# Interaction features and a three-layer network on one core: twelve pair vectors instead of fourteen, joined comparisons, whole casts, other eviction order, and fewer pauses of GpSimd

### Which function is being tuned?

```python
e = jnp.stack([tbl_0[ids[:, 0]], ..., tbl_25[ids[:, 25]]], axis=1)
combined = jnp.concatenate([dense[:, None, :], e], axis=1)       # 512 x 27 x 128
inter = jnp.einsum('bfd,bgd->bfg', combined, combined)
iu, ju = jnp.triu_indices(27, k=1)                               # 351 pairs
h = jnp.concatenate([dense, inter[:, iu, ju], dense], axis=1)    # 607 columns
h = jnp.maximum(h @ W_top1 + b_top1, 0.0)                        # 512
h = jnp.maximum(h @ W_top2 + b_top2, 0.0)                        # 256
y = h @ W_top3                                                   # 1
```

### What does the change do?

Six things change.

**Pair vectors.** 12 vectors in place of 14, in three blocks of four in place of four blocks, all of 128 rows. The five pad slots of xT now repeat the dense vector and the first group of gathered features, and twelve vectors hold all pairs; plan_pairs finds which slot and vector hold which pair. ACT copies twelve columns of a unit, DVE lays twelve others over them, and then three single columns in a second instruction that waits for the first. The dense bank and each tile's first group are copied twice, once to their own slots and once to the repeated ones. The masks come from memory by a DMA, so POOL, DVE and the two memsets of the pads no longer make them.

**Joined comparisons.** DVE's three comparisons of a half become one instruction over 1536 elements, with both operands repeated by a step of zero.

**Whole casts.** From the second table on, the cast and the low part are one instruction each for 1024 elements; the cast waits for the whole one-hot product that used the buffer, not for half of it.

**Write order.** A group's eviction walks in the order of xT, four neighbouring elements at a time, and reads PSUM with a step of 128 elements. Evictions of one-hot tables and of the dense bank keep their order.

**Who empties.** DVE empties the first group of every tile, and of tiles 2 and 3 the third; before it emptied the second and fourth of tiles 2 and 3.

**Pauses.** For tiles 0 and 1 POOL pauses only behind the second and the fourth group.

```diff
+AGAIN = [0] + [1 + NOH + g for g in range(4)]
+SLOTS = FEATURES + len(AGAIN)
+VECTORS = 12
+SINGLES = FEATURES - 2 * VECTORS
+SINGLES_AT = 3
...
-BLOCKS = 4
+BLOCKS = 3
...
+SHORT_RUNS_FROM = 2
+def cast_pieces(i):
+    return HALVES if i == 0 else 1
...
     for i in range(NOH):
-        steps += front(i + 2) + [("onehot", i)] + rest(i + 2)
+        n = i + 2
+        if n < NOH:
+            steps += [("cast", n, 0), ("onehot", i), ("bcast", n), ("mark", n, 0), ("low", n, 0), ("mark", n, 1)]
+        else:
+            steps.append(("onehot", i))
...
-            if s[0] == "layer2" or (s[0] == "layer1" and s[2] == 1) or (s[0] == "group" and s[1] > 1 and s[2] % 2):
+            if s[0] == "layer2" or (s[0] == "layer1" and s[2] == 1):
+                emptied_by[s] = "vector"
+            if s[0] == "group" and (s[2] == 0 or (s[1] > 1 and s[2] == 2)):
                 emptied_by[s] = "vector"
...
-            sp.dma_start(wp[:, 0:full, :], w_pairs[:, 0:full, :]).then_inc(wp_loaded, 16)
-            sp.dma_start(wp[0:last, full:BLOCKS, :], w_pairs[0:last, full:BLOCKS, :]).then_inc(wp_loaded, 16)
+            sp.dma_start(overlaid[:], masks).then_inc(masks_loaded, 16)
+            sp.dma_start(wp[:], w_pairs).then_inc(wp_loaded, 16)
...
-                    pool.wait_ge(rows_in[t][g], 16 * (len(group) - 1))
+                    if t >= SHORT_RUNS_FROM or g % 2:
+                        pool.wait_ge(rows_in[t][g], 16 * (len(group) - 1))
...
             _, t, g = s
-            s0, n = 1 + NOH + GROUPS[g][0], len(GROUPS[g])
-            return (xT[:, t, :, :, s0:s0 + n].rearrange("p q j s -> p s j q"),
-                    src[:, 0:n * P].rearrange("p (s j q) -> p s j q", s=n, j=4))
+            n = len(GROUPS[g])
+            firsts = [1 + NOH + GROUPS[g][0]]
+            if firsts[0] in AGAIN:
+                firsts.append(FEATURES + AGAIN.index(firsts[0]))
+            for s0 in firsts:
+                yield (xT[:, t, :, :, s0:s0 + n],
+                       src[:, 0:n * P].rearrange("p (s j q) -> p q j s", s=n, j=4))
...
-                    dst, src = unit_columns(s, REACH, VECTORS)
+                    dst, src = unit_columns(s, slice(SINGLES, FEATURES, 2), slice(0, VECTORS))
                     nc.scalar.copy(dst, src).then_inc(base_copied, 1)
...
-                    for c in half_chunks(half)[0]:
-                        last = nc.vector.tensor_scalar(onehot[:, i % 2, c, :], bcast_bank(i, "vector"),
-                                                       row[:, c:c + 1], None, ALU.is_equal)
-                    last.then_inc(onehots_ready["vector"], 1)
+                    chunks = half_chunks(half)[0]
+                    c = slice(chunks[0], chunks[-1] + 1)
+                    nc.vector.tensor_tensor(
+                        onehot[:, i % 2, c, :],
+                        bcast_bank(i, "vector").unsqueeze(1).broadcast_to([P, len(chunks), BATCH]),
+                        row[:, c].unsqueeze(2).broadcast_to([P, len(chunks), BATCH]), ALU.is_equal
+                    ).then_inc(onehots_ready["vector"], 1)
...
-                    dst, src = unit_columns(s, 0, REACH)
-                    mask = overlaid[:].unsqueeze(1).unsqueeze(3).broadcast_to([P, 4, REACH, UNITS[u][1]])
-                    nc.vector.copy_predicated(dst, mask, src).then_inc(staged, 1)
+                    quads = UNITS[u][1]
+                    dst, src = unit_columns(s, slice(SINGLES + 1, FEATURES, 2), slice(0, VECTORS))
+                    nc.vector.copy_predicated(dst, overlay_mask(slice(0, VECTORS), quads), src).then_inc(odd_overlaid, 1)
+                    dve.wait_ge(odd_overlaid, n + 1)
+                    dst, src = unit_columns(s, slice(0, SINGLES), slice(SINGLES_AT, SINGLES_AT + SINGLES))
+                    nc.vector.copy_predicated(dst, overlay_mask(slice(VECTORS, VECTORS + SINGLES), quads), src
+                                              ).then_inc(staged, 1)
```

More of the change, by code:

```diff
@@ L17 @@
 from contextlib import ExitStack
+from itertools import combinations
 import numpy as np
@@ L64, with cast_number, vector_of, plan_pairs @@
 GATHER_TILES = 3
[L67 to L72, removed]
+SHORT_RUNS_FROM = 2
+def cast_pieces(i):
+    return HALVES if i == 0 else 1
+def cast_number(i, piece):
+    return sum(cast_pieces(k) for k in range(i)) + piece
+def vector_of(slot):
+    return SINGLES_AT + slot if slot < SINGLES else (slot - SINGLES) // 2
+def plan_pairs():
+    rows_of = [[f] + [FEATURES + n for n, g in enumerate(AGAIN) if g == f] for f in range(FEATURES)]
+    pair_at = {}
+    def place(pair, seen):
+        for a, b in (pair, pair[::-1]):
+            for r in rows_of[a]:
+                cell = (r, vector_of(b))
+                if cell in seen:
+                    continue
+                seen.add(cell)
+                if cell not in pair_at or place(pair_at[cell][0], seen):
+                    pair_at[cell] = (pair, b)
+                    return True
+        return False
+    for pair in combinations(range(FEATURES), 2):
+        assert place(pair, set())
+    return pair_at
+PAIR_AT = plan_pairs()
 def plan_steps():
@@ L135, in emptied, with build @@
     return sum(EMPTIED_BY[s] == engine for s in USES[:last_use + 1])
-def build(nc, dense, ids_cols, ids_rows, tables, w_pairs, w_dense_a, w_dense_b, b1, w2, b2, w3, out):
+def build(nc, dense, masks, ids_cols, ids_rows, tables, w_pairs, w_dense_a, w_dense_b, b1, w2, b2, w3, out):
     ctx = ExitStack()
@@ L404, in _ @@
                         nc.scalar.copy(denseT[:], bank[USE[s] % RING][:]).then_inc(denseT_copied, 1)
-                    dst, src = feature_bank(s)
-                    nc.scalar.copy(dst, src).then_inc(freed["scalar"], 1)
+                    for dst, src in feature_banks(s):
+                        last = nc.scalar.copy(dst, src)
+                    last.then_inc(freed["scalar"], 1)
         @block.vector
@@ L422, in _ @@
                     dve.wait_ge(bank_full, USE[s] + 1)
-                if s[0] == "cast":
-                    _, i, half = s
-                    dve.wait_ge(high_ready, HALVES * i + half + 1)
-                    c = half_columns(half)
+                if s[0] == "low":
+                    _, i, piece = s
+                    dve.wait_ge(high_ready, cast_number(i, piece) + 1)
+                    c = cast_columns(i, piece)
                     nc.vector.tensor_tensor(parts[:, i % 2, 1, c], table[:, i % 3, c],
@@ L573, in _ @@
                         for r in range(BLOCKS):
[L574 to L575 removed]
+                            last = nc.tensor.matmul(to, wp[:, r, h], pairs[:, t % 2, r, :],
                                                     start=False, stop=(r == BLOCKS - 1))
@@ L598, in pair_rows, with overlay_masks @@
     rows = np.full((P, BLOCKS), -1)
-    for m in range(VECTORS):
-        for slot in range(FEATURES):
-            column = m if m < slot <= m + REACH and m < REACH else m + REACH
-            if (slot - column) % FEATURES in range(1, REACH + 1):
-                lo, hi = sorted((SLOT_FEATURE[slot], SLOT_FEATURE[column]))
-                rows[32 * (m // BLOCKS) + slot, m % BLOCKS] = DIM + first[lo] + hi - lo - 1
-    assert sorted(rows[rows >= 0]) == list(range(DIM, DIM + FEATURES * REACH))
-    return rows
+    for (r, m), (pair, _) in PAIR_AT.items():
+        lo, hi = sorted(SLOT_FEATURE[slot] for slot in pair)
+        rows[32 * (m // BLOCKS) + r, m % BLOCKS] = DIM + first[lo] + hi - lo - 1
+    assert sorted(rows[rows >= 0]) == list(range(DIM, DIM + FEATURES * (FEATURES - 1) // 2))
+    return rows
+def overlay_masks():
+    slots = list(range(SINGLES + 1, FEATURES, 2)) + list(range(SINGLES))
+    masks = np.zeros((SLOTS, len(slots)), np.int32)
+    for (r, m), (_, column) in PAIR_AT.items():
+        if column in slots:
+            masks[r, slots.index(column)] = 1
+    return np.tile(masks, (4, 1))
 def kernel(**inputs):
@@ L636 @@
     out = nc.dram_tensor("out", (BATCH, 1), F32, kind="ExternalOutput").ap()
-    build(nc, aps["dense"], aps["ids_cols"], aps["ids_rows"], [aps[f"tbl_{t}"] for t in range(TABLES)],
+    build(nc, aps["dense"], aps["masks"], aps["ids_cols"], aps["ids_rows"], [aps[f"tbl_{t}"] for t in range(TABLES)],
           aps["w_pairs"], aps["w_dense_a"], aps["w_dense_b"], aps["b1"], aps["w2"], aps["b2"], aps["w3"], out)
```

102 lines of the change are left out of this document (37 added, 65 removed).

### What did one profiled run look like?

How to read it: one execution, slowest core, us unless ns; L and a number is a source line. 1 busy time by engine, 2 the same in 40 slices (tenths; PEclk the granted TensorE clock), 3 DMA queues, 4 the chain that set the end, 5 groups by cost and what they waited for, 6 DMA issues and landing times.

```text
span 125.9 us, 1988 instructions
## 1 busy us (share of the span) xinstructions
PE 116.4 (92%) x717; PEld 96.8 (77%) x717; DVE 83.1 (66%) x160; ACT 77.2 (61%) x142; POOL 63.0 (50%) x75
## 2 busy tenths in 40 slices
PE   4979999999999899989799969999999959999991
PEld 4647686676666666666699959999999759999970
DVE  3889999999999999995013733673348251371222
ACT  0499799999999999993632733861239503272100
POOL 4843857472747770778686686776567400000000
PEclk9999999999999999999999999999999999999999
DMA  3991755252644697011121121211112100000000
GB/s 81 325 388 63 228 190 150 104 178 69 216 107 143 223 327 284 27 56 47 42 61 43 47 65 42 56 48 47 42 42 56 48 5 0 0 0 0 5 0 1
DMA packets 4933, 12.13 MB, mean 96 GB/s; under 512 B 1614, under 2 KB 1874, under 8 KB 4924
## 3 DMA queue, kind: packets, MB, share of 16 engines
q1 hardware_dynamic: 2856, 7.79, 18.1%
q0 software_dynamic: 2048, 4.20, 12.3%
q10 hardware_dynamic: 20, 0.02, 0.1%
HBM read 12.00 MB, written 0.00 MB: 95 GB/s over the span
## 4 chain that ended last, share of the span: by engine, by line
PE 60%; ACT 16%; issue 9%; POOL 7%; DMA 4%; DVE 2%; POOLq 0%; ACTq 0%; DVEq 0%
PE bank L528 23%; PE gram L558 15%; PE bank L575 9%; POOL gath L283 7%; ACT xT L406 4%; DMA gath<-in_tbl,idx 4%; PE gram L508 4%; ACT parts L358 3%; ACT distance L368 3%; PE bank L587 3%; PE bank L541 3%; PE bank L572 2%; PE bank L496 2%; ACT pairs L389 2%; ACT onehot L372 1%
## 5 line engine op out<-in xcount | busy, mean ns | idle before, releaser
L283 POOL DMA_INDIRECT gath<-in_tbl,idx x64 | 61.7, 964 | 35.3 <-DMA gath<-in_tbl,idx 19.3
L528 PE MATMUL bank<-onehot,parts 128*128 128x512 f32 x160 | 42.7, 414 | 1.5 <-DVE parts L428 0.6
L435 DVE TENSOR_SCALAR onehot<-gram,row 128x512 fp32r<-128x512 f32 x60 | 41.2, 742 | 0.0
L528 PEld LDWEIGHTS bank<-onehot,parts 128*128 128x128 f32 x160 | 30.1, 197 | 11.4 <-issue 4.3
L558 PE MATMUL gram<-xT 128*128 128x108 f32 x256 | 29.4, 276 | 3.1 <-DVE stage L446 1.2
L558 PEld LDWEIGHTS gram<-xT 128*128 128x128 f32 x256 | 29.0, 192 | 3.7 <-issue 2.3
L406 ACT COPY xT<-bank 128x512 f32<-128x512 f32 x23 | 23.8, 1072 | 5.1 <-PE bank L528 3.7
L446 DVE COPY_PREDICATED stage<-overlaid,gram 128x416 f32<-128x416 int32 x16 | 9.8, 617 | 24.8 <-ACT stage L382 24.8
L382 ACT COPY stage<-gram 128x448 f32<-128x448 f32 x16 | 8.4, 533 | 23.9 <-PE gram L558 23.9
L575 PE MATMUL bank<-pairs,wp 128*128 128x128 f32 (+1 forms) x128 | 16.9, 275 | 0.0
L575 PEld LDWEIGHTS bank<-pairs,wp 128*128 128x128 f32 (+1 forms) x128 | 15.6, 192 | 0.0
(11 more groups left out here) (37 smaller groups left out, 45.3 us busy)
## 6 DMA issues: line engine op xcount, KB each, us to landing
table<-in_tbl SPq DMA_DIRECT2D x10, 512.0 KB, 3.6
gath<-in_tbl,idx POOLq DMA_INDIRECT x64, 2.6
wp<-in_w_pairs SPq DMA_DIRECT2D x1, 512.0 KB, 4.9
w_sb<-in_w SPq DMA_DIRECT2D x1, 512.0 KB, 6.6
wp<-in_w_pairs SPq DMA_DIRECT2D x1, 384.0 KB, 5.8
dense_sb<-in_dense SPq DMA_DIRECT2D x1, 256.0 KB, 5.5
wd<-in_w_dense_a SPq DMA_DIRECT2D x1, 256.0 KB, 6.7
wd<-in_w_dense_b SPq DMA_DIRECT2D x1, 256.0 KB, 7.3
```

What stands on the lines that cost most here:

```text
L283: nc.gpsimd.indirect_dma_start(gath[:, t % GATHER_TILES, s, :], None, tables[GATHERED[s]], bass.IndirectOffsetOnAxis(idx[:, t * TABLES + G ...
L435: last = nc.vector.tensor_scalar(onehot[:, i % 2, c, :], bcast_bank(i, "vector"), row[:, c:c + 1], None, ALU.is_equal)
L528: last = nc.tensor.matmul(dst[:], parts[:, i % 2, part, c * DIM:(c + 1) * DIM], onehot[:, i % 2, c, :], start=(c == 0 and part == 0), stop ...
```

### How long did it take before?

| | |
|---|---|
| median of 3 runs | 127.57 us (127.54 to 127.67) |
| the profiled execution, its own time | 127.75 us |
| its span | 125.9 us |
| busy: PE, DVE, ACT, POOL | 116.4, 83.1, 77.2, 63.0 us |
| granted TensorE clock, mean of the span | 0.998 |
| the chain that ended last: PE, ACT, issue, POOL, DMA, DVE | 60%, 16%, 9%, 7%, 4%, 2% |

### Did it help?

The kernel now needs 3.9% less time.

The changed kernel takes 123.62 us (median of 4 runs, 122.37 to 124.81), the kernel before 127.62 beside it, and their ratio is 0.9607 [0.958, 0.9633]. The ratios leave out runs that a lower clock of TensorE disturbed (124.33 and 124.81 here, one of five in e5, four of seven in e7, six of twelve in e10), except four of ten in e3, one in e10 and one of the kernel before beside e9 and e10, which at a granted clock of 0.984 to 0.987 are still in. Forecast were 121.5 us, 120.0 to 124.5, and faster. The profiled execution takes 122.37 us with a span of 120.6, so 5.38 us less than the 127.75 of before, where the sum said 6.1.

The account below looks back on a forecast made before the run. PE, ACT and DVE within 7% in the one-hot stage, then PE, bound the kernel; 3.15 - 0.48 + 1.78 - 0.7 + 0.8 + 1.57 = 6.1 us off 127.75 gives 121.65, median about 121.5, range 120.0 to 124.5.

Parts of the forecast that it names:

- One-hot stage: PE goes at its own pace, neither DVE nor ACT holding it; last product ends at 57.5, not 60.66: 3.15 us off.
- rival (c): One-hot stage: joining costs what it saves, 1.98 us a comparison; DVE ends 4.5 us late, 126.0 us; chance 0.05.
- Hole: PE's wait in tile 1's gram: the longer way of copy and overlays is on the path twice, 0.48 us lost.
- layer1 of tiles 0 and 1, handover, last group: PE's path: a block less in layer1 saves 1.78 us, late bank handovers lose 0.7, the last group saves about 0.8.
- Evictions: Group copies writing runs of four take 0.6 us on ACT, 0.66 on DVE; four elements fill a line of 16 bytes.
- Tail: Behind the last gram: layer1 of tiles 2 and 3 saves 1.78, less about 0.2 of tile 3's wait for moves: 1.57 us.
- POOL: Four pauses taken out idled 8.7 us; last gather lands at 92.1 at best, 4.7 us may be lost before PE waits.
- the pauses that stay may grow: POOL: remaining pauses may take back some of the 8.7 us, with up to eight gathers in flight beside table loads.
- (a): Group evictions stay at 1.07 us, about 2.5 us less gain, 124.0 us; chance 0.07.
- (b): Longer runs give POOL nothing, PE starts the last group at 100.94: 125.5 us; chance 0.08.
- (d): Slower than before: repeated operands slow the joined comparison; at two passes (3.2 us) about 149 us; chance 0.05.
- (e): No effect: something unseen keeps PE at 5.2 us a table and POOL at 100.8; chance 0.01.

Follow-up runs that it names:

- e5: Changed kernel with four blocks multiplied in layer1 again, the third block's product added twice: 124.75 us, ratio 0.9755 to the kernel before.
- e7: Changed kernel with the moves of tiles 0, 1 and 2 taken from directly behind each tile's last overlay to later places: ratio 0.941 to the kernel before.
- e10: Kernel before with the joined comparisons alone: ratio 0.9921 to the kernel before, runs of 125.86 to 127.51 us.
- e3: Changed kernel with three separate comparisons for a half, as before: 127.31 us, ratio 1.0031 to the kernel before.
- e9: e8 with xT begun one element (4 bytes) later, so runs of four begin at multiples of 16 bytes: 118.74 us, ratio 0.9279 to the kernel before.
- e4: Changed kernel with group evictions written in the bank's order, single elements, as before: 124.87 us, ratio 0.9796 to the kernel before.
- e1: Changed kernel whose low part subtracts the ids' broadcast from PSUM, not its high half from SBUF: 122.89 us, ratio 0.9612 to the kernel before.
- e2: Changed kernel with POOL's pause behind every group again: 123.69 us, ratio 0.9704 to the kernel before.
- e8: e7 with layer1's wait for moves later, second copies made from xT, and POOL's pause waiting for the group before the last: 119.50 us, ratio 0.9358.

### Why was the prediction right, and where it was off?

The direction, the range and the mechanism of each large term held; 0.7 us of the 6.1 were missing, most of it in one step.

- **One-hot stage**, 3.15: right, 3.08 from the second product on. The joined comparison goes from start to start in 1.67 (forecast 1.65; bounds 1.62 and 1.98), and DVE's last one ends at 53.00 + 1.74 = 54.74, where the last product wants it at 54.07 + 1.83 = 55.90. So the spare is 1.2 us, not 1.7. e3 shows that 1.98 costs nearly the whole gain, and rival (c)'s lateness of 4.5 us came out as 4.6. That ACT too takes 5.22 holds for tables with a group in them (the one without takes 4.40, from cast to cast at 40.92 and 45.32); at the end of the stage DVE came last, and joining alone brought its end forward by 1.6 us (e10).
- **Hole**, -0.48: 0.40 more wait at 71.43, 0.46 in the starts. Right.
- **layer1 of tiles 0 and 1, handover, last group**, 1.78 - 0.7 + 0.8 = 1.88: measured 1.75. The sum is right by luck, since two errors cancel. The handover was assumed as half a copy at two places, 0.7 together, and cost 1.0: 0.70 at the third group of tile 3 (e5 gives 0.73, 0.89 less 0.16) and 0.30 at layer2 of tile 0, which begins 80.78 - 78.67 = 2.11 us behind the start of four groups' transposes, before 83.90 - 82.09 = 1.81. The last group gained 0.93 in place of 0.8: 0.55 with its wait for the gather, and 0.38 with its eviction.
- **Evictions**, 0.6 and 0.66: 0.71 and 0.69. The mechanism was right, and e4 shows what the old order costs. The step that failed in size is "which four elements fill": four elements are 16 bytes, but a group's first slot, 11, begins at byte 44 of a row of 128. The Trainium skill, "SBUF — State Buffer", section "Specifications (TRN2)", has lines of 16 bytes and a penalty for each crossing to a new line. The trace agrees once that is applied to where the run begins: on ACT 0.71 across two lines, 0.57 to 0.59 in one (e9).
- **Tail**, 1.57: measured 1.11. This is the mis-sized term. Tile 3's wait for its moves was put at 0.2 and cost about 0.65, of which PE's idle time at 109.84 is 0.41; the moves end at 109.6 because a unit's way (copy, overlay, second overlay, moves) got longer, while tile 2's layer1, which covers them, got 0.89 shorter. By e5 the wait is worth 1.78 - 1.15 = 0.63.
- **POOL**, 8.7 us earlier at best: 4.4 at tile 2, and 5.3 at the last gather (93.02, before 98.32). The pauses gave 9.3, but the step "the pauses that stay may grow" named only a part of the loss: low parts of DVE, now whole ones of 1.21 us in place of halves of 0.68, hold gathers for 5.0 us ahead of tile 2. The two losses are not added: where nothing holds the gathers (e1), the pauses that stay do grow, and tile 2 starts 7.0 us earlier than before. At the last gather 3.4 of the margin of 4.7 us were used, so it cost nothing here; e7, whose PE comes earlier, has to wait. A page bears on this: the Trainium skill, "SBUF — State Buffer", section "Who interferes with whom", says that a DVE instruction with two inputs from SBUF contends with a GpSimd instruction that reads SBUF. The traces agree, with 0.95 against up to 1.94 us. The same section infers that such an operation leaves the generation of descriptors alone. These gathers were held all the same; whether in reading their ids from SBUF or in making descriptors, no run here shows.
- **Rivals.** (a) put the old write order at 2.5 us more; e4, which has it, takes 2.4 more by the ratios. (b) said 125.5 without POOL's gain; e2 gives 123.69, since even with all pauses tile 2 starts 1.7 us earlier than before, and PE waits less. (d) and (e) did not come.

### What carries over to other kernels?

What an edit is worth depends on what comes last beside it: the pauses alone gave 0.2 us and the joined comparison alone 1.0, while without the pauses the rest loses 1.2 us of its gain, and without the joined comparison nearly all of it. Ahead of a change, write down for each term what then comes last behind it; here a shorter layer1 uncovered the moves and the second copy. Where a copy writes runs of four float32, look at where the runs begin: here a start at a multiple of 16 bytes made ACT's copy of 512 elements 0.57 to 0.59 us in place of 0.71.

### What did the runs show of the hardware?

**Operands.** A TENSOR_TENSOR whose two inputs repeat with a step of zero, one of them from PSUM, runs at the pace of a plain one: 1746 ns for 1536 elements against 1211 for 1024.

**The first product.** It took 5.84 us in the changed kernel, 5.42 in e4, 5.93 in e8 and 6.41 in e9, and the changed kernel's next ones 3.66. In the changed kernel its first seven matmuls read 628 ns, later ones 389. The granted clock reads 1.00 there, so the rows don't show what holds it. These are single profiled runs of four kernels; what differs there, up to a microsecond, moves the products behind it.

**TensorE's clock.** In e7's profiled run it fell behind the wait for POOL. Busy time of each engine in four stretches, the granted clock behind POOL's:

```profile
90.00:94.00 4.00, 4.00 (x33) 3.85 (x32) 1.76 (x4) 0.62 (x2) 3.08 (x4) 1.00 0.20 49
94.00:97.00 3.00, 1.15 (x7) 0.54 (x5) 2.33 (x10) 0.09 (x1) 0.62 (x1) 1.00 0.17 44
97.00:100.00 3.00, 2.33 (x13) 2.33 (x14) 0.38 (x2) 2.76 (x9) 0.00 (x0) 0.69 0.00 0
100.00:105.00 5.00, 5.00 (x40) 5.00 (x40) 1.69 (x4) 1.01 (x3) 0.00 (x0) 0.84 0.01 3
```

PE was busy for 1.15 of 3 us, and in the next 3 us the granted clock was 0.69 on average, so for the larger part of them it was at the lower of its two levels, 1.2 GHz; the gram that began there took 9.02 us instead of 7.39. In e5 the same followed the hole of 1.57 us (0.81 and 0.84), and in e10 the wait of 1.38 us (0.77 from 100 to 105 us). Such a hole is not enough: the profiled run of the changed kernel has the one of 1.57 us too, and its granted clock reads 1.00 behind it. That a hole is the cause at all was not tested by itself; e8, whose PE has none, did not show it in five runs.
